# Values of two channel blocks side by side: a criss-cross aggregation worked in pairs of blocks

## The chip, the cores and the metric

The kernel runs on one core of a Trainium2 chip. The time is device time of one launch in microseconds (us), and the fewer the better. Three runs gave 6103.81 to 6112.35 us, with a median of 6107.35 us.

## What is computed

The input is x, 8 images of 512 channels of 96 x 96 pixels in fp32. The first layer is a criss-cross attention: every pixel looks at its row and its column.

```
q, k, v = 1x1 convolutions of x (64, 64 and 512 channels)
e_row[i, y, x] = sum_c q[c, y, x] k[c, y, i]
e_col[i, y, x] = sum_c q[c, y, x] k[c, i, x]     (-1e30 where i == y)
attn = softmax over the 192 energies of a pixel
out = sum_i a_row[i, y, x] v[:, y, i] + sum_i a_col[i, y, x] v[:, i, x]
x1 = gamma * out + x
```

The second layer whitens x1: the channels form groups of 16. Over all images and pixels it takes the mean and the covariance of a group, mixes in 0.001 of the identity, factors it (Cholesky) and multiplies the centred channels by the inverse factor.

## The kernel before

The kernel is written engine by engine. Each engine has its own program and waits on semaphores, and each of SP and ScalarE (ACT) issues DMAs on a queue of its own. A loop runs over the 8 images `n`. Channels come in KC = 4 blocks of 128.

Within an image the first part computes q and k (24 steps), the energies and their exponentials, and the values v in NT = 36 tiles of 256 pixels. TensorE multiplies (L867), ScalarE writes the high fp16 half of a value tile into `vbuf` (`values_high`, L463), VectorE its low half (`values_low`, L660), and ScalarE stores the tile to `v_dram` (`store_v`, L469). Meanwhile ScalarE puts x plus the bias of blocks 0 and 1 into the accumulators `qk[:, 0]` and `qk[:, 1]` (`residual`, L482).

The second part is the aggregation stage. It goes block by block. For block `cc` the accumulator is `qk[:, cc % 2]`, and there are 24 units: 12 groups of R = 8 rows, then 12 groups of 8 columns. For a unit SP loads a tile of values from `v_dram` into one of four places (`fetch_v` and `load_v`, L295 to L303): 96 partitions, 8 lines, and 512 B (128 channels, high and low half) for each pixel, 384 KB in all. `v_dram` is laid out as image, block, pixel, half, channel. So in a row tile each pixel is a piece of its own of 512 B, and in a column tile the 8 neighbours of a row lie side by side, 4 KB. The places are the two halves of `xt` and the two halves of `xs`, free after the last value tile. TensorE makes 24 matmuls per unit into one of three PSUM slots (L949), and VectorE adds the slot to the accumulator (L779). In the row form the update runs through both memories in order. In the column form it reads PSUM in order and steps through the accumulator in SBUF by 384 B.

After its 24 units a block goes to memory and into its Gram matrix. ScalarE stores the accumulator in six pieces to `y_dram` (L593). In 18 banks of 512 pixels TensorE turns it by transposes (L959), ScalarE casts a high part (L599), VectorE makes the low part (L783), and TensorE multiplies (`products`, L969 and L971). VectorE adds the sums to `gram_sb` (L787, L789).

The accumulators of blocks 2 and 3 are filled from x by SP in six pieces of 768 KB each (`load_residual`, L305): the pieces of block cc + 1 are issued between the row tiles of block cc, four of them behind the first four tiles, each when the previous block in that accumulator has been turned and stored. All six count on one semaphore, and when it is full ScalarE adds the bias to the whole accumulator by one instruction (L588).

The order of SP's queue within the stage is that of its program: tiles, in between the residual pieces, then the next image's x (L276). Each of its DMAs waits in that order. On ScalarE the order is bias, then stores and casts of the block.

The last part, after all images, factors the covariances and passes once over `y_dram` (L992).

## Time and profile before

| | |
|---|---|
| median of three runs | 6107.35 us |
| the profiled execution | 6093.91 us |
| its span, first to last instruction | 6092.2 us |
| mean granted clock of TensorE, share of full | 0.875 |
| TensorE matmuls busy | 5178.8 us (85%) |
| VectorE busy | 3296.3 us (54%) |
| ScalarE busy | 2142.0 us (35%) |
| moved by DMA | 1314.73 MB in 844,167 packets |

The busy times are sums over the whole span, and matmuls are pipelined, so 85% does not say that TensorE is the limit everywhere. The stages of an image have different limits. The rows further down cut the span into stretches; in them a DMA share of 1 means that all 16 DMA engines were busy all the time, and the clock column is TensorE's granted clock as a share of 2.4 GHz, a mixture of its two levels. Such a row names the stretch, its length, the busy time of TensorE's matmuls, its weight loads, VectorE, ScalarE and GpSimd, then clock, DMA share and GB/s; image 0's stretches come as rows, columns and Gram products of blocks 0 to 3.

### The profile page before, as it was taken

The numbers are of one execution on the slowest core, as the hardware profiler recorded it, in microseconds if no ns is written. First come the engines' busy times: TensorE is split into PE (matmuls) and PEld (weight loads), VectorE is DVE, ScalarE is ACT, GpSimd is POOL, SyncE is SP. The second block draws the span as 40 slices with busy tenths as digits, with TensorE's granted clock in tenths as the row PEclk, the third lists the DMA queues.
The fourth block names the chain that finished last, engine by engine and source line by source line (L and its number), as shares of the span: only waits on it lengthen the run. The fifth ranks groups of instructions, "written<-read, shape, count | busy, mean of one in ns | idle before, by whom it ended". The sixth has DMA issues, their size and how long they took to land.

```text
span 6092.2 us, 120968 instructions
## 1 busy us (share of the span) xinstructions
PE 5178.8 (85%) x41538; PEld 4207.9 (69%) x41538; DVE 3296.3 (54%) x3879; ACT 2142.0 (35%) x3231; POOL 1247.3 (20%) x1067
## 2 busy tenths in 40 slices
PE   8987899879987898789977998789978997857777
PEld 6777687767777677767776777768776777723333
DVE  6446653666456744666366645674367635633333
ACT  3432245223522344224522353234422452222222
POOL 1530036002510054003600152004400360000000
PEclk8898979787988889787978799888978797889999
DMA  5468735983588636973597457863698358869999
GB/s 171 131 191 250 233 94 168 251 238 116 160 223 232 200 111 184 261 244 85 165 247 232 130 156 218 237 218 103 173 254 259 83 164 234 257 277 428 428 428 399
DMA packets 844167, 1314.73 MB, mean 216 GB/s; under 512 B 39744, under 2 KB 728416, under 8 KB 810976
## 3 DMA queue, kind: packets, MB, share of 16 engines
q1 hardware_dynamic: 635200, 832.78, 47.5%
q10 hardware_dynamic: 208544, 476.13, 20.7%
q8 instruction: 288, 4.72, 0.3%
q14 instruction: 135, 1.11, 0.1%
HBM read 836.34 MB, written 453.55 MB: 212 GB/s over the span
## 4 chain that ended last, share of the span: by engine, by line
issue 59%; PE 14%; POOL 13%; DMA 11%; POOLq 2%; DVE 1%; SPq 0%; ACT 0%; DVEq 0%; ACTq 0%
DMA att<-y_dram 9%; POOL xs L392 7%; PE pair L907 5%; POOL pbuf L400 5%; PE bank L907 3%; PE bank L992 1%; PE pair L992 1%; DMA xt<-v_dram 1%; PE pair L867 1%; PE pair L949 1%; DVE att L724 1%; PE gram_ps L969 1%; POOLq L400 1%; POOLq L391 1%; PE bank L959 0%
## 5 line engine op out<-in xcount | busy, mean ns | idle before, releaser
L867 PE MATMUL pair<-wv_hi,xs 128*128 128x512 f32 x4608 | 1514.1, 400 | 114.5 <-POOL xs L392 89.0
L392 POOL TENSOR_TENSOR xs<-xt,xs 128x512 fp32r<-128x512 f32 x576 | 769.1, 1344 | 3362.5 <-ACT xs L450 3361.6
L867 PEld LDWEIGHTS pair<-wv_hi,xs 128*128 128x128 f32 x4608 | 875.5, 190 | 353.8 <-POOL xs L392 137.4
L660 DVE SCALAR_TENSOR_TENSOR vbuf<-pair,cst,vbuf 128x512 f16<-128x512 f32 x576 | 405.8, 746 | 1030.9 <-ACT vbuf L463 1030.3
L867 PE MATMUL pair<-wv_lo,xs 128*128 128x512 f32 x2304 | 909.9, 395 | 0.0
L779 DVE SCALAR_TENSOR_TENSOR qk<-pair,cst,qk 128x768 f32 x512 | 684.1, 1355 | 388.7 <-PE pair L949 385.6
L599 ACT ACTIVATE ytr<-bank,cst 128x512 f16<-128x512 f32 x384 | 263.2, 688 | 1159.1 <-PE bank L959 1158.8
L450 ACT CAST xs<-xt 128x512 fp32r<-128x512 f32 x576 | 376.6, 656 | 736.4 <-DMA xt<-x 427.6
L949 PE MATMUL pair<-att,xt 96*128 96x96 f16 x6144 | 400.9, 240 | 204.5 <-DMA xt<-v_dram 120.6
L876 PE MATMUL bank<-att,wqk 128*128 128x384 f32 x1536 | 515.9, 498 | 44.5 <-issue 44.5
L949 PEld LDWEIGHTS pair<-att,xt 96*128 96x128 f16 x6144 | 370.6, 118 | 221.7 <-issue 149.2
L992 PE MATMUL bank<-att,vbuf 128*128 128x384 f32 x768 | 335.7, 519 | 211.4 <-DMA att<-y_dram 163.9
L836 DVE TENSOR_SCALAR att<-pair,cst 128x384 f32<-128x384 f32 x384 | 237.2, 618 | 476.9 <-DMA out<-att 332.9
L867 PEld LDWEIGHTS pair<-wv_lo,xs 128*128 128x128 f32 x2304 | 438.1, 190 | 82.4
L876 PEld LDWEIGHTS bank<-att,wqk 128*128 128x128 f32 x1536 | 297.5, 195 | 252.8 <-issue 61.8
L949 PE MATMUL pair<-att,xs 96*128 96x96 f16 x6144 | 392.3, 235 | 84.0 <-DMA xs<-v_dram 75.8
L949 PEld LDWEIGHTS pair<-att,xs 96*128 96x128 f16 x6144 | 360.0, 116 | 102.5 <-issue 56.4
L779 DVE SCALAR_TENSOR_TENSOR qk<-bank,cst,qk 128x768 f32 x256 | 344.4, 1345 | 144.8 <-PE bank L949 144.0
L680 DVE TENSOR_REDUCE xmax<-att 128x1536 f32 x192 | 332.3, 1751 | 153.3 <-DMA att<-x 115.3
L907 PE MATMUL pair<-qk 64*96 64x96 f16 x3072 | 380.5, 300 | 9.4 <-DVE vbuf L660 7.4
L622 ACT ACTIVATE att<-bank,cst 128x384 f32<-128x384 f32 x384 | 209.9, 579 | 506.1 <-DMA out<-att 416.9
L992 PEld LDWEIGHTS bank<-att,vbuf 128*128 128x128 f32 x768 | 126.3, 189 | 377.9 <-issue 286.6
(139 smaller groups left out, 7362.0 us busy)
## 6 DMA issues: line engine op xcount, KB each, us to landing
att<-x SPq DMA_DIRECT2D x192, 768.0 KB, 5.8
xt<-x SPq DMA_DIRECT2D x288, 512.0 KB, 4.5
v_dram<-vbuf ACTq DMA_DIRECT2D x288, 512.0 KB, 5.2
xt<-v_dram SPq DMA_DIRECT2D x384, 384.0 KB, 5.1
xs<-v_dram SPq DMA_DIRECT2D x384, 384.0 KB, 5.4
y_dram<-qk ACTq DMA_DIRECT2D x192, 768.0 KB, 6.3
att<-y_dram SPq DMA_DIRECT2D x128, 1152.0 KB, 17.8
out<-att ACTq DMA_DIRECT2D x128, 1152.0 KB, 19.2
```

The lines of the kernel that those rows point to most:

```text
L392: pool.tensor_tensor(xs[:, q, 1, :, :], xt[:, u, :, q::SUB], xs[:, q, 0, :, :].bitcast(F32), ALU.subtract).then_inc(xs_lo, 1)
L400: pool.tensor_tensor(pstage[:, v, :, :], att_lines[:, ds(l, RT), :], factor[:, ds(l, RT)].unsqueeze(2).broadcast_to([H, RT, H]), ALU.mult) ...
L450: nc.scalar.copy(xs[:, q, 0, :, :], xt[:, u, :, q::SUB]).then_inc(xs_hi, 1)
L599: nc.scalar.activation(ytr_slots[u][:, :, 0:P], turn_ps[u].rearrange("p (s c) -> p s c", c=P), ACT.Copy, scale=y_up).then_inc(bank_high, 1)
L660: last = nc.vector.scalar_tensor_tensor(vout[:, u, :, q, 1, :], pair[:, u, q, :].rearrange("p (k c) -> p k c", c=P), v_up, vout[:, u, :, q ...
L680: nc.vector.tensor_reduce(xmax[:, ds(j * QS + u, 1)], xq[:, u, :, :], AX.XY, ALU.max, apply_absolute_value=True).then_inc(x_seen, 1)
L779: nc.vector.scalar_tensor_tensor(dst, agg_lines(u), v_down, dst, ALU.mult, ALU.add).then_inc(pair_free, 1)
L867: last = nc.tensor.matmul(pair[:, u, q, :], lhs, rhs, start=i == 0, stop=i == len(terms) - 1)
L876: last = nc.tensor.matmul(bank[:, u % 2, 0:TQ], wqk[:, k, :], xq[:, u, k, :], start=k == 0, stop=k == KC - 1)
L907: last = nc.tensor.matmul(agg_lines((e + 2) % 3)[0:H, r, :], qk_line(q, o, l), qk_line(k, o, l), start=i == 0, stop=i == 2)
L949: last = nc.tensor.matmul(agg_lines(a % 3)[:, r, :], vin[v][0:H, r, vh * P:(vh + 1) * P], att_parts[:, a * R + r, ah, :], start=i == 0, st ...
L992: nc.tensor.matmul(dst, wmat[:, cc, :], fy[:, u, (2 * b + e) * FB:(2 * b + e + 1) * FB], start=True, stop=True).then_inc(fin_ready[e], 1)
```

## The change

1. `v_dram` holds blocks in pairs: image, pair, pixel, block of the pair, half, channel. A pixel of a pair is 1 KB, and a column tile's run of 8 neighbours is 8 KB. The stores of value tiles go in runs of 2 KB in place of 1 KB, and the instructions of `values_high` and `values_low` take another order of the same elements.
2. The stage goes by pairs. A tile serves two units, one for each block. There are 24 tiles of 768 KB per pair, in four places: a new buffer `vnew`, all of `xt`, all of `xs`, and `vbuf`. For the first pair the four tiles are fetched as the places become free: the first into `vnew` when ten stores of each half of `vbuf` have landed, the last into `vbuf` when all have.
3. A column unit's update goes through the accumulator in runs of 8 neighbours and reads PSUM with a step of one line (128 fp32).
4. After the 48 units of a pair, the stores of both accumulators are issued in the first half of one run of 36 banks of Gram products.
5. The residual of blocks 2 and 3 is loaded within the Gram products of the first pair, behind the first four tiles of the second pair. Each piece has a semaphore of its own. ScalarE adds the bias piece by piece within the second half of those Gram products (the last three pieces behind them), and VectorE's row updates wait for their piece.

The diff, cut to its core:

```diff
-    v_dram = nc.dram_tensor("v_dram", [N, KC, HW, 2, P], F16)
+    v_dram = nc.dram_tensor("v_dram", [N, NP, HW, 2, 2, P], F16)
...
+        vnew = ctx.enter_context(nc.sbuf_tensor("vnew", [P, 2 * R * 2 * P], F16))
...
+        vin = [place.rearrange("p (r l h c) -> p r l h c", r=R, l=2, h=2) for place in (vnew[:, :], xt_flat, xs_flat, vbuf[:, :])]
...
 SP
+                def load_v(k, o, g, v):
+                    sp.wait_ge(pair_ready, (g + v) * 2 + n * PAIR_READY + (READY_A + k * UNITS_A + o * 2 * NG - 2 * VB + 2))
+                    fetch_v(k, o, g + v, v)
...
+                sp.wait_ge(v_stored[0], n * (8 * NT) + (160 + 16))
+                sp.wait_ge(v_stored[1], n * (8 * NT) + (160 + 16))
+                fetch_v(0, 0, 0, 0)
+                sp.wait_ge(xs_lo, n * UNITS + UNITS)
+                sp.wait_ge(biased, n * BIASED + (4 + NT - V_FIRST))
+                fetch_v(0, 0, 1, 1)
+                sp.wait_ge(unit_read, n * UNITS + (UNITS + 4))
+                fetch_v(0, 0, 2, 2)
+                for u in range(2):
+                    sp.wait_ge(v_stored[u], n * (8 * NT) + (8 * NT + 16))
+                fetch_v(0, 0, 3, 3)
+                for k in range(NP):
+                    if k > 0:
+                        for v in range(VB):
+                            load_v(k, 0, 0, v)
                         for u in range(2):
+                            for p in range(YP):
+                                sp.wait_ge(bank_ready, n * BANK_USES + (BANK_G + u * NB + p * 3 + 5))
+                                sp.wait_ge(y_stored[u][p], n * (NP * 16) + 32)
+                                sp.dma_start(qk[:, u, p * Y_PIECE:(p + 1) * Y_PIECE],
+                                             x_px[n, :, 2 + u, p * Y_PIECE:(p + 1) * Y_PIECE]).then_inc(acc_loaded[u][p], 16)
+                    with sp.Fori(1, NG // VB) as g:
+                        for v in range(VB):
+                            load_v(k, 0, g * VB, v)
+                    with sp.Fori(0, NG // VB) as g:
+                        for v in range(VB):
+                            load_v(k, 1, g * VB, v)
...
 ScalarE
+                def add_bias(u, p):
+                    act.wait_ge(acc_loaded[u][p], n * 16 + 16)
+                    piece = qk[:, u, p * Y_PIECE:(p + 1) * Y_PIECE]
+                    nc.scalar.activation(piece, piece, ACT.Identity, bias=out_bias[:, 2 + u:3 + u]).then_inc(acc_biased[u], 1)
+
+                for k in range(NP):
+                    act.wait_ge(pair_free, n * PAIR_USES + (PAIR_A + 2 + (k + 1) * UNITS_A))
+                    for cu in range(2):
+                        cc = 2 * k + cu
+                        for p in range(YP):
+                            if cu == 0:
+                                for u in range(2):
+                                    act.dma_start(y_dram[n, 2 * k + u, :, p * Y_PIECE:(p + 1) * Y_PIECE],
+                                                  qk[:, u, p * Y_PIECE:(p + 1) * Y_PIECE]).then_inc(y_stored[u][p], 16)
+                            for u in range(3):
...
+                            if k == 0 and cu == 1:
+                                add_bias(0, p)
+                                if p >= YP // 2:
+                                    add_bias(1, p - YP // 2)
+                    if k == 0:
+                        for p in range(YP // 2, YP):
+                            add_bias(1, p)
...
 VectorE
+                            for u in range(NG):
+                                cu = u % 2
+                                l = (j * (NG // 2) + u // 2) * R
+                                dve.wait_ge(pair_ready, n * PAIR_READY + j * NG + (READY_A + k * UNITS_A + o * TILES + u + 1))
+                                if k > 0 and o == 0:
+                                    dve.wait_ge(acc_biased[cu], n * YP + j * (YP // 2) + (u // 4 + 1))
+                                dst = acc4[:, cu, ds(l, R), :] if o == 0 else acc4[:, cu, :, ds(l, R)]
+                                lines = agg_lines(u % 3) if o == 0 else agg_lines(u % 3).rearrange("p r y -> p y r")
+                                nc.vector.scalar_tensor_tensor(dst, lines, v_down, dst, ALU.mult, ALU.add).then_inc(pair_free, 1)
...
 TensorE
+                    for a in range(UNITS_A):
+                        t, cu = divmod(a, 2)
+                        v = t % VB
...
+                        for r in range(R):
+                            for i, (vh, ah) in enumerate(((1, 0), (0, 1), (0, 0))):
+                                last = nc.tensor.matmul(agg_lines(a % 3)[:, r, :], vin[v][0:H, r, cu, vh, :],
+                                                        att_parts[:, t * R + r, ah, :], start=i == 0, stop=i == 2)
...
-    nc = bacc.Bacc("TRN2", target_bir_lowering=False, num_devices=1)
+    nc = bacc.Bacc("TRN2", target_bir_lowering=False, num_devices=1, dynamic_dma_scratch_size=4096)
```

Here NP = 2 pairs, VB = 4 places, TILES = 24 and UNITS_A = 48 units per pair.

## Rows read from the trace of the kernel before

**Rows 1.** Busy time by stretch, sum over the eight aggregation stages (last line).

```profile
sum 2232.52, PE 1773.48 PEld 1651.89 DVE 1458.01 ACT 521.23 POOL 0.00; mean PE 221.69 PEld 206.49 DVE 182.25 ACT 65.15 POOL 0.00
```

**Rows 2.** Image 0, by stretch: us, engines' busy us (instructions), clock, DMA share, GB/s.

```profile
402.71:425.71 23.00, 19.31 (x306) 18.74 (x307) 12.19 (x12) 0.00 (x0) 0.00 (x0) 0.72 0.87 202
425.71:447.71 22.00, 14.47 (x275) 13.32 (x271) 19.27 (x13) 0.00 (x0) 0.00 (x0) 0.89 0.98 231
447.71:470.24 22.53, 22.07 (x235) 19.88 (x236) 14.03 (x20) 12.27 (x18) 0.00 (x0) 0.88 1.01 345
470.24:494.94 24.70, 17.38 (x274) 16.35 (x270) 12.20 (x13) 0.00 (x0) 0.00 (x0) 0.72 1.05 245
494.94:521.40 26.46, 19.07 (x288) 18.51 (x288) 19.66 (x13) 7.99 (x1) 0.00 (x0) 0.74 0.72 196
521.40:542.98 21.58, 20.47 (x216) 18.46 (x216) 14.12 (x20) 12.38 (x18) 0.00 (x0) 0.92 0.97 342
542.98:573.89 30.91, 18.70 (x288) 17.75 (x288) 12.22 (x13) 0.00 (x0) 0.00 (x0) 0.72 0.85 211
573.89:598.45 24.56, 17.67 (x288) 17.11 (x288) 19.07 (x12) 7.98 (x1) 0.00 (x0) 0.79 0.81 205
598.45:619.35 20.90, 19.66 (x235) 18.00 (x236) 13.94 (x21) 12.16 (x18) 0.00 (x0) 1.00 0.69 250
619.35:639.40 20.05, 15.62 (x279) 14.87 (x276) 12.20 (x13) 0.00 (x0) 0.00 (x0) 0.83 0.87 204
639.40:660.50 21.10, 15.05 (x288) 13.88 (x284) 19.02 (x12) 0.00 (x0) 0.00 (x0) 0.92 0.70 184
660.50:682.33 21.83, 20.44 (x216) 18.18 (x216) 14.08 (x21) 12.28 (x18) 0.00 (x0) 0.92 0.98 353
```

**Rows 3.** L949 on TensorE: idle before it (us, times) until these.

```profile
  DMA xt<-v_dram: 198.9, 144
  DMA xs<-v_dram: 99.1, 122
```

**Rows 4.** Timeline of TensorE, block 2's first units: start us, us, what, idle before.

```profile
547.87 4.02 PE L949 MATMUL pair<-att,xt 96*128 96x96 f16 x48 [5.54 <-issue]
551.69 1.41 PE L949 MATMUL bank<-att,xs 96*128 96x96 f16 x24
552.94 1.18 PE L949 MATMUL pair<-att,xs 96*128 96x96 f16 x24
553.96 1.18 PE L949 MATMUL pair<-att,xt 96*128 96x96 f16 x24
```

**Rows 5.** DMA queues 622 to 634 us, row tiles: packets, MB, share of 16 engines.

```profile
q1 hardware_dynamic: 5073, 2.54, 95.3%
```

**Rows 6.** The same, 640 to 652 us: column tiles.

```profile
q1 hardware_dynamic: 824, 2.88, 93.3%
```

**Rows 7.** The same, 200 to 390 us: stores of values.

```profile
q10 hardware_dynamic: 15548, 15.43, 22.9%
```

**Rows 8.** The same, 5450 to 6050 us: stores of the final pass.

```profile
q10 hardware_dynamic: 15672, 128.40, 50.6%
```

**Rows 9.** L779 on VectorE, 404 to 426 us (rows): ns min/median/max.

```profile
L779 DVE SCALAR_TENSOR_TENSOR qk<-pair,cst,qk x8: 1017/1018/1019, 405.0 to 423.7; 128x768 f32 x8
```

**Rows 10.** The same, 426 to 448 us (columns).

```profile
L779 DVE SCALAR_TENSOR_TENSOR qk<-pair,cst,qk x8: 1593/1689/1720, 426.3 to 444.4; 128x768 f32 x8
```

**Rows 11.** Groups on VectorE, 5330 to 5425 us: busy us, mean ns, idle before.

```profile
L797 DVE TENSOR_TENSOR qk<-qk 32x256 f32<-32x256 f32 x1 | 0.6, 574 | 0.0
...
L796 DVE TENSOR_TENSOR qk<-qk 32x256 f32<-32x256 f32 x1 | 0.4, 411 | 16.1 <-DMA qk<-gram_dram 16.1
```

**Rows 12.** Timeline of VectorE, start of block 0's Gram products.

```profile
449.71 0.75 DVE L783 SCALAR_TENSOR_TENSOR ytr<-bank,cst,ytr 128x512 f16<-128x512 f32 x1 [2.01 <-ACT ytr L599]
```

**Rows 13.** DMA queues 600 to 619 us: stores of block 2.

```profile
q10 hardware_dynamic: 863, 4.71, 61.6%
```

**Rows 14.** L588 on ScalarE: ns min/median/max.

```profile
L588 ACT ACTIVATE qk<-qk,cst x16: 7978/7982/7992, 495.4 to 5222.5; 128x9216 f32<-128x9216 f32 x16
```

More of the change, by code:

```diff
@@ L119, in criss_cross_whitening_kernel @@
         cst = sb("cst", [P, 26])
[L121 to L124 removed]
+        vout = vbuf[:, :].rearrange("p (u k s l h c) -> p u k s l h c", u=2, k=NP, s=SUB, l=2, h=2)
+        xt_flat = xt[:, :, :, :].bitcast(F16).rearrange("p u k t -> p (u k t)")
+        xs_flat = xs[:, :, :, :, :].bitcast(F16).rearrange("p u h k c -> p (u h k c)")
+        vin = [place.rearrange("p (r l h c) -> p r l h c", r=R, l=2, h=2) for place in (vnew[:, :], xt_flat, xs_flat, vbuf[:, :])]
+        VB = len(vin)
         xq = att[:, 0, 0:QS * KC * TQ].rearrange("p (u k t) -> p u k t", u=QS, k=KC)
@@ L214, in criss_cross_whitening_kernel @@
         staged = sem("staged")
-        acc_loaded = [sem(f"acc_loaded{u}") for u in range(2)]
+        acc_loaded = [[sem(f"acc_loaded{u}_{p}") for p in range(YP)] for u in range(2)]
+        acc_biased = [sem(f"acc_biased{u}") for u in range(2)]
         y_stored = [[sem(f"y_stored{u}_{p}") for p in range(YP)] for u in range(2)]
@@ L658, in values_low @@
                     dve.wait_ge(v_high, n * NT + t + 1)
-                    for q in range(SUB):
+                    for k in range(NP):
                         last = nc.vector.scalar_tensor_tensor(
-                            vout[:, u, :, q, 1, :], pair[:, u, q, :].rearrange("p (k c) -> p k c", c=P), v_up,
-                            vout[:, u, :, q, 0, :], ALU.mult, ALU.subtract)
+                            vout[:, u, k, :, :, 1, :], pair[:, u, :, k * 2 * P:(k + 1) * 2 * P].rearrange("p s (l c) -> p s l c", l=2), v_up,
+                            vout[:, u, k, :, :, 0, :], ALU.mult, ALU.subtract)
                     last.then_inc(pair_free, 1)
@@ new lines, in _, with turn, products @@
+                with pe.Fori(0, NP) as cp:
+                    for a in range(UNITS_A):
+                        t, cu = divmod(a, 2)
+                        v = t % VB
+                        if a == 0:
+                            pe.wait_ge(bank_free, n * BANK_USES + (BANK_G + 2))
+                        if cu == 0:
+                            pe.wait_ge(v_loaded[v], n * (NP * TILES // VB * 16) + cp * (TILES // VB * 16) + (t // VB + 1) * 16)
+                        if a < 3:
+                            pe.wait_ge(pair_free, n * PAIR_USES + cp * UNITS_A + (PAIR_A + 2))
+                            pe.wait_ge(bank_free, n * BANK_USES + cp * (2 * NB) + (BANK_G + 2))
+                        else:
+                            pe.wait_ge(pair_free, n * PAIR_USES + cp * UNITS_A + (PAIR_A + a))
+                        for r in range(R):
+                            for i, (vh, ah) in enumerate(((1, 0), (0, 1), (0, 0))):
+                                last = nc.tensor.matmul(agg_lines(a % 3)[:, r, :], vin[v][0:H, r, cu, vh, :],
+                                                        att_parts[:, t * R + r, ah, :], start=i == 0, stop=i == 2)
+                        last.then_inc(pair_ready, 1)
+                    def turn(b):
+                        cu, c = divmod(b, NB)
+                        if b == 0:
+                            pe.wait_ge(pair_free, n * PAIR_USES + cp * UNITS_A + (PAIR_A + 2 + UNITS_A))
+                        pe.wait_ge(bank_free, n * BANK_USES + cp * (2 * NB) + (BANK_G + max(b, 2)))
+                        for s in range(SB):
+                            last = nc.tensor.transpose(turn_ps[b % 3][:, s * P:(s + 1) * P],
+                                                       qk[:, cu, (c * SB + s) * P:(c * SB + s + 1) * P], ident[:, :])
+                        last.then_inc(bank_ready, 1)
+                    def products(b):
+                        cu, c = divmod(b, NB)
+                        if c == 0:
+                            pe.wait_ge(gram_added, n * KC + cp * 2 + (cu + 1))
+                        pe.wait_ge(bank_free, n * BANK_USES + cp * (2 * NB) + (BANK_G + b + 3))
+                        for s in range(SB):
+                            nc.tensor.matmul(gram_ps[:, 0:GC], ytr_slots[b % 3][:, s, 0:P], ytr_slots[b % 3][:, s, :],
+                                             start=c == 0 and s == 0, stop=False, skip_group_check=True)
+                            last = nc.tensor.matmul(gram_ps[:, 2 * P:GC], ytr_slots[b % 3][:, s, P:2 * P], ytr_slots[b % 3][:, s, 2 * P:GC],
+                                                    start=False, stop=c == NB - 1 and s == SB - 1, skip_group_check=True)
+                        last.then_inc(ytr_free, 1)
+                    turn(0)
+                    turn(1)
+                    for b in range(2 * NB):
+                        if b + 2 < 2 * NB:
+                            turn(b + 2)
+                        products(b)
```

161 lines of the change are left out of this document (33 added, 128 removed).

## The prediction

> **What bounds the kernel now.** First the stretches of the eight aggregation stages: each of the 8 images spends 279 us on average in the stage that the change rewrites, 2,232 us of the span in all [rows 1]. The rest of an image (projections, energies) and the final pass keep their instructions, apart from the form of the stores of the values; I leave them alone. Then image 0 cut into its twelve stretches, rows, columns and Gram products of four blocks [rows 2]. The column to read is the DMA share: the row stretches run at 0.85 to 1.05, the columns of blocks 1 to 3 only at 0.70 to 0.81, the Gram products at about 1 except block 2's, 0.69, which has no residual to load. TensorE is often at half its clock there (0.72 is a mixture of 1.2 and 2.4 GHz) while it waits for tiles: before its aggregation matmuls it waited 198.9 + 99.1 = 298 us for values [rows 3]. So the stage is bound by the transfers, and in the columns about equally by VectorE.
>
> Work of the DMA engines in image 0, share times length over the twelve stretches, is 244.4 us of 279.6; up to the last Gram products it is 223.0 of 257.8, 34.8 us idle. Of these the columns hold 18.8, block 2's Gram products 6.5 and its rows 4.6; there TensorE also waits 5.54 us at the turn of its loop [rows 4].
>
> **Layout of the values.** A row tile was 768 pieces of 512 B, a column tile 96 of 4 KB; a pair's row tile is 768 of 1 KB, its column tile 96 of 8 KB, for two blocks. Where only such pieces flow, 512 B cost 95.3% of 12 us of 16 engines over 2.54 MB / 512 B, 36.9 ns [rows 5]; 4 KB cost 93.3% over 2.88 MB / 4 KB, 254 ns [rows 6]. The straight line through both gives 68 ns for 1 KB and 502 ns for 8 KB. The cheapest bounds are a 1 KB store over 128 partitions, 22.9% of 190 us over 15.43 MB, 46 ns [rows 7], and the 9 KB stores of the final pass, 50.6% of 600 us over 128.40 MB / 9,216 B, 349 ns or 310 for 8 KB [rows 8]; the dearest is no gain per byte, 74 and 508. I take the line, since its rows are the same tensor over the same 96 partitions. In time of all 16 engines a row tile then costs 3.26 us in place of 2 x 1.77, a column tile 3.01 in place of 2 x 1.53. Per image, 24 row and 24 column tiles: 24 x 0.28 + 24 x 0.04 = 7.7 us less. SP issues 48 tile loads an image in place of 96. The stores of the values go from 1 KB to 2 KB pieces; by the line they can only gain, and I price that at nothing, since their queue is busy 22.9% of the time [rows 7].
>
> That the larger pieces should not reach the final pass's rate has a rule beside it: the Trainium skill, "SBUF — State Buffer", section "Door 1: The DMA port swizzle", says that partitions 0 to 63 reach only 8 of the 16 ports. With its 27.2 GB/s a port, 512 of a tile's 768 KB could not land in under 2.4 us (an estimate from that page); by this alone 24 x (3.05 - 2.4) = 16 us an image could go from the columns, against 1 by the line.
>
> **VectorE's update.** As many instructions, 96 an image. The row form takes 1.02 us [rows 9]. The column form, 1.69 us, steps 384 B through SBUF for reading and writing [rows 10]. It now goes through SBUF in runs of 8 elements, and reads PSUM with a step of 512 B, which no row shows. Lower bound: the row form, 1.02. Upper: SBUF's price of a stepped read, (574 - 411) ns over 256 elements = 0.64 ns each [rows 11], over 768 makes 1.51. It may be dearer (a rival below). I take 1.3; anything up to 1.5 gives the same sum, since a column tile feeds two units per 3.01 us. Matmuls keep their number: a unit starts every 1.02 us at full clock, every 1.91 at half [rows 4]; half clock is slower than the supply of 1.5 to 1.6, but eight units are buffered.
>
> **Gram products and order.** Blocks join in pairs: 36 banks in a run. Four Gram stretches sum to 86.8 us, so two are 43.4; one start less saves the 2.0 us that VectorE waits there [rows 12]: 41.4. The y stores of a pair, 2 x 61.6% of 19 us = 23.4 us [rows 13], are all issued by ScalarE in the first half. The residual of blocks 2 and 3 (12 pieces) is now loaded entirely in the first Gram products, behind four prefetched tiles on SP's queue and ahead of the fifth; a piece waits for its store and its bank, and behind it on SP wait the next tiles. On ScalarE the one bias instruction of 7.98 us [rows 14] becomes six, at least 1.33 each, and each waits for its piece; behind it stand the casts of the next banks, so TensorE's turns, VectorE's low parts and the next residual pieces. In the last three groups of the second block two biases and three casts (2 x 1.33 + 3 x 0.69) need 4.7 us where 3.1 is the pace, and DMA work of some 63 us (three of the four prefetched tiles, some 9; 23.4 of stores; 30 of residual, whose 9.4 MB I take at a quarter above the stores' price) stands against 41.4: the first Gram products become longer, to about 55 us. I cost this at nothing beyond the sum, because the transfers are the longer chain; without this cover it is 14 us. The turn of TensorE's loop, 5.54 us, falls into the same debt.
>
> **The sum,** per image. DMA work 244.4 - 7.7 = 236.7. Under the last Gram products lie 23.4 of stores and 9.7 of the next image's loads (0.98 x 21.83 - 11.7): 33.1, and 203.6 remain ahead. Before the stage starts three tiles of 3.26 are fetched in place of four of 1.77: 2.7 less, 200.9. Idle I set at 15: 3 at the start, where the fourth tile waits for the last stores, 2 for the last tile's matmuls, 10 in columns at half clock. Then 200.9 + 15 + 41.4 = 257.3 against 279.6: 22.3 less, eight times 178 us. The profiled execution took 6093.9 (span 6092.2) and would take 5916; the median of the runs is 13.4 higher, so 6107.4 - 178, rounded to **5930**.
>
> **Rivals.**
> 1. **The pieces are cheap.** If 1 KB costs 56 ns and 8 KB 406 (halfway to the bounds), tiles cost 2.7 and 2.4 and work falls by 35, not 7.7; with 10 us of idle back as VectorE's and TensorE's share the gain is 40 an image: 5790. For it speaks that 128-partition rows reach these prices; against it that no 96-partition row does. At both bounds the engines' own pace would be left, 48 x 1.02 + 48 x 1.3 + 83 = 194 an image, near 5430.
> 2. **The column update stays at 1.69 us.** Columns then take the 94.1 us of [rows 2] in place of the 82 that the sum holds (72 and 10 idle): 10 us gained an image, 6025.
> 3. **The idle time stays.** The waits for residual pieces on SP and ScalarE open as much as the old ones did, 34.8 in place of 15: 2.5 us an image, 6087. For it: two queues now have a wait ahead of everything else. Against: tiles lie four deep, twice the bytes.
> 4. **Slower: the stepped PSUM read is dear.** It decides from 2.2 us on, (82 + 22.3) / 48. At three times SBUF's price an element costs 1.92 ns more: 2.5 us, 48 x 2.5 = 120 us of columns, 15.5 us an image lost, 6231. For it: the only stepped reads of VectorE in the trace do cost more. Against: they are SBUF's. The Trainium skill, "PSUM — Partial Sum Buffer", section "Specifications (TRN2)", gives PSUM lines of 8 bytes and says any non-contiguous pattern slows matmuls significantly; it speaks of matmuls, and no run here shows it for VectorE's reads.
>
> **How the numbers follow.** Forecast 0.50, rival 1 0.15, rival 2 0.17, rival 3 0.09, rival 4 0.09. The range of 5760 to 6090 takes in the forecast with idle between 0 and 30, rivals 2 and 3 and over half of rival 1; it leaves out rival 4, some of rival 3 and the far end of rival 1. About 0.2%, 12 us, is what a measurement of this kernel can tell from no change. Faster: forecast, rivals 1 and 2, and a part of 3: 0.84. Within 0.2%: 0.06. Slower: 0.10.
>
> **What would show it.** Right: the column form of the update at or below 1.5 us; 1 KB pieces near 68 ns and 8 KB near 500 with a DMA share near 1 from the first row tile to the last column tile; the first Gram products longer than the second; a stage of about 257 us. Wrong: a column form over 2 us; a share well under 0.9 in the rows of the second pair, with TensorE waiting on the bias of a piece; pieces at half these prices.

## The result, and the profile after

The changed kernel takes 6035.05 us (median of 4 runs, 6031.24 to 6046.61), against 6109.85 for the kernel before beside it (4 runs): a ratio of 0.9877, 95% interval [0.9851, 0.9903]. That is 75 us faster where 178 were forecast. The profiled execution took 6046.61, 47.3 less than that of before; it lies 11.6 above the median of its kernel, that of before 15.9 below the median here.

From the page of the changed kernel, its span, two groups (busy us, mean ns, idle before) and an issue row (last column: median us to landing); behind them, from the page of before, the same group of TensorE and the same issue row:

```profile
span 6044.9 us, 118776 instructions
...
L877 PE MATMUL pair<-wv_hi,xs 128*128 128x512 f32 x4608 | 1514.2, 400 | 210.1 <-POOL xs L390 184.7
...
L788 DVE SCALAR_TENSOR_TENSOR qk<-pair,cst,qk 128x768 f32 x512 | 519.9, 1017 | 392.5 <-PE pair L959 388.3
...
xt<-x SPq DMA_DIRECT2D x288, 512.0 KB, 5.1
```

```profile
L867 PE MATMUL pair<-wv_hi,xs 128*128 128x512 f32 x4608 | 1514.1, 400 | 114.5 <-POOL xs L392 89.0
...
xt<-x SPq DMA_DIRECT2D x288, 512.0 KB, 4.5
```

L788 is the update: rows and columns are one line now, all at 1.02 us. L877 (L867 before) is outside the aggregation: TensorE's first matmuls of the value projections. GpSimd makes the low part of x that they read. They waited 89.0 us for it before and wait 184.7 now, and the loads of x that feed them land in 5.1 us by median, 4.5 before.

The sum line over the eight aggregation stages of the changed kernel, as [rows 1]:

```profile
sum 2104.85, PE 1606.65 PEld 1493.70 DVE 1212.89 ACT 523.81 POOL 0.00; mean PE 200.83 PEld 186.71 DVE 151.61 ACT 65.48 POOL 0.00
```

2232.52 became 2104.85: the stages gave 127.7 us, 16.0 an image. The span fell by 47.3 only, so 80.4 us, 10 an image, were lost outside the stages, where the change stores the values in another form, takes their casts in another order and fetches the first tiles at other times.

Image 0 in its six stretches, rows, columns and Gram products of each pair, columns as in [rows 2]:

```profile
413.20:454.30 41.10, 31.87 (x580) 30.94 (x581) 24.25 (x24) 0.00 (x0) 0.00 (x0) 0.84 1.05 222
454.30:492.90 38.60, 26.45 (x576) 24.74 (x574) 24.39 (x24) 0.00 (x0) 0.00 (x0) 1.00 1.02 240
492.90:549.40 56.50, 42.93 (x432) 37.59 (x432) 27.25 (x40) 36.19 (x45) 0.00 (x0) 0.88 0.97 365
549.40:592.50 43.10, 31.44 (x578) 30.38 (x579) 24.00 (x24) 5.12 (x4) 0.00 (x0) 0.84 0.87 189
592.50:632.70 40.20, 29.63 (x576) 27.98 (x576) 24.25 (x25) 0.00 (x0) 0.00 (x0) 0.92 0.85 201
632.70:674.83 42.13, 38.02 (x432) 34.27 (x432) 27.47 (x41) 24.18 (x36) 0.00 (x0) 1.00 0.87 338
```

Share times length over the first five stretches is 209.0 us of DMA work in 219.5, so 10.5 are idle, where [rows 2] had 34.8. The share counts packets that overlap more than once and passes 1 in two of these stretches, so the line between work and idle time is a rough one. The first Gram products take 56.5 us, the second 42.1. The stage starts at 413.20 where it started at 402.71: the loss ahead of it is in plain view.

What the tiles cost, from the transfers of the changed kernel in 429 to 447 us (row tiles) and in 469 to 482 us (column tiles): packets, MB, share of 16 engines, over 100% where packets overlap:

```profile
q1 hardware_dynamic: 4011, 4.03, 110.9%
...
q1 hardware_dynamic: 455, 3.20, 100.5%
```

By the prediction's way of reckoning, 110.9% of 18 us of 16 engines over 4.03 MB / 1 KB is 81 ns a piece, and 100.5% of 13 us over 3.20 MB / 8 KB is 535 ns; forecast were 68 and 502. By bytes, a row tile of 786,432 B takes 3.5 us at 4.03 MB in 18 us, a column tile 3.2 at 3.20 MB in 13. Reckoned by bytes in the same way, two tiles of before take 3.7 us in rows (2.54 MB in 12 us, [rows 5]) and 3.3 in columns (2.88 MB in 12 us, [rows 6]).

The turn from pair 0 to pair 1 in slices of 5 us (columns as above), and TensorE's timeline there:

```profile
545.00:550.00 5.00, 3.18 (x37) 2.47 (x34) 2.75 (x5) 4.17 (x4) 0.00 (x0) 0.93 0.47 150
550.00:555.00 5.00, 1.85 (x24) 1.85 (x25) 0.00 (x0) 4.52 (x4) 0.00 (x0) 0.76 0.04 14
555.00:560.00 5.00, 5.00 (x73) 5.00 (x71) 2.77 (x3) 0.00 (x0) 0.00 (x0) 0.56 0.27 70
```

```profile
548.58 0.17 PE L981 MATMUL gram_ps<-pbuf 128*128 128x2 f16 x1
553.15 4.02 PE L959 MATMUL pair<-att,vnew 96*128 96x96 f16 x48 [4.41 <-issue]
556.97 2.12 PE L959 MATMUL bank<-att,xt 96*128 96x96 f16 x24
558.89 1.41 PE L959 MATMUL pair<-att,xt 96*128 96x96 f16 x24
```

From 550 to 555 us the transfers stand at a share of 0.04 while all four tiles of the next pair lie in memory: SP can fetch a fifth only when TensorE has read the first, TensorE is late from the long Gram products and from the turn of its loop, and it begins near half clock (0.56 granted from 555 to 560 us; 48 matmuls in 4.02 us). SP issues the fifth tile at 557.42 us. By the shares, 11.1 of these 15 us are idle.

### The profile page after: what moved, and what is told of

It reads as the page before. It is cut to its first block, busy times and chain, and to the rows that moved or that the text cites. A ratio compares the mean times of both kernels' runs of the same rounds, so it can differ in the third digit from the quotient of the medians.

```text
span 6044.9 us, 118776 instructions
## 1 busy us (share of the span) xinstructions
PE 5014.7 (83%) x41538; PEld 4051.1 (67%) x41538; DVE 3044.1 (50%) x3879; ACT 2134.1 (35%) x3311; POOL 1244.3 (21%) x1067
## 4 chain that ended last, share of the span: by engine, by line
issue 59%; PE 13%; POOL 12%; DMA 11%; POOLq 2%; DVE 1%; SPq 0%; ACT 0%; DVEq 0%; ACTq 0%
DMA att<-y_dram 9%; POOL xs L390 7%; PE pair L917 5%; POOL pbuf L398 5%; PE bank L917 3%; PE bank L1002 1%; PE pair L1002 1%; PE pair L877 1%; DMA vbuf<-v_dram 1%; DVE att L731 1%; POOLq L398 1%; PE pair L959 1%; DMA xt<-v_dram 0%; PE gram_ps L979 0%; POOLq L389 0%
## 5 line engine op out<-in xcount | busy, mean ns | idle before, releaser
L877 PE MATMUL pair<-wv_hi,xs 128*128 128x512 f32 x4608 | 1514.2, 400 | 210.1 <-POOL xs L390 184.7
L877 PEld LDWEIGHTS pair<-wv_hi,xs 128*128 128x128 f32 x4608 | 875.5, 190 | 450.0 <-POOL xs L390 234.5
L877 PE MATMUL pair<-wv_lo,xs 128*128 128x512 f32 x2304 | 909.3, 395 | 0.0
L599 ACT ACTIVATE ytr<-bank,cst 128x512 f16<-128x512 f32 x384 | 257.3, 685 | 1440.1 <-PE bank L969 1426.2
L788 DVE SCALAR_TENSOR_TENSOR qk<-pair,cst,qk 128x768 f32 x512 | 519.9, 1017 | 392.5 <-PE pair L959 388.3
L877 PEld LDWEIGHTS pair<-wv_lo,xs 128*128 128x128 f32 x2304 | 438.5, 190 | 82.4
L793 DVE SCALAR_TENSOR_TENSOR ytr<-bank,cst,ytr 128x512 f16<-128x512 f32 x384 | 281.4, 749 | 279.7 <-ACT ytr L599 275.9
L979 PE MATMUL gram_ps<-ytr 128*128 128x258 f16 x1536 | 275.3, 279 | 134.0 <-DVE ytr L793 133.0
L917 PEld LDWEIGHTS pair<-qk 64*96 64x96 f16 x3072 | 370.4, 215 | 14.1 <-DVE vbuf L667 8.4
L788 DVE SCALAR_TENSOR_TENSOR qk<-bank,cst,qk 128x768 f32 x256 | 260.3, 1017 | 152.0 <-PE bank L959 150.6
L461 ACT ACTIVATE vbuf<-pair,cst 128x1024 f16<-128x1024 f32 x288 | 319.0, 1108 | 32.8 <-PE pair L877 32.8
```

Source lines behind the costliest of these rows:

```text
L461: nc.scalar.activation(vout[:, u, :, :, :, 0, :], pair[:, u, :, :].rearrange("p s (k l c) -> p k s l c", k=NP, l=2), ACT.Identity, scale=v ...
L788: nc.vector.scalar_tensor_tensor(dst, lines, v_down, dst, ALU.mult, ALU.add).then_inc(pair_free, 1)
L793: nc.vector.scalar_tensor_tensor(ytr_slots[u][:, :, P:2 * P], turn_ps[u].rearrange("p (s c) -> p s c", c=P), y_up, ytr_slots[u][:, :, 0:P] ...
L877: last = nc.tensor.matmul(pair[:, u, q, :], lhs, rhs, start=i == 0, stop=i == len(terms) - 1)
L917: last = nc.tensor.matmul(agg_lines((e + 2) % 3)[0:H, r, :], qk_line(q, o, l), qk_line(k, o, l), start=i == 0, stop=i == 2)
```

## The experiments

Differences "against the changed kernel" are those of the medians. The runs were not all taken together, and the kernel before had medians of 6106 to 6116 us beside them, so some 10 us of such a difference say nothing. The change's own parts are taken first, then the turn between the pairs, then the price of a tile.

**Stores of values in 1 KB pieces.** The store of one tile of values (512 KB in runs of 2 KB) becomes two DMAs of 256 KB in runs of 1 KB; the counts of the waits follow.

```diff
...
-                    act.dma_start(v_tile[n, ds(t * P, P), :, :],
-                                  vout[:, u, :, :, :, :, :].rearrange("p k s l h c -> p k (s l h c)")).then_inc(v_stored[u], 16)
+                    for s in range(SUB):
+                        act.dma_start(v_tile[n, ds(t * P, P), s, :, :],
+                                      vout[:, u, :, s, :, :, :].rearrange("p k l h c -> p k (l h c)")).then_inc(v_stored[u], 16)
```

> The changed kernel, its value tiles stored in 1 KB pieces again (two DMAs per tile), the rest of the layout kept. Theory A: pieces of 2 KB on ScalarE's queue take turns with the 1 KB pieces of the x loads, so every second x load lands 0.9 us later (5.4 in place of 4.5 us), and the projection stretch of an image is 10 us longer than before. Then the x loads land in 4.5 us again, image 0's aggregation starts near 403 us in place of 413.2, and the time falls by about 80 us, to 5955. Rival: the delay comes from the new order of the value casts or from the early tile fetch; then the start stays near 413 and the time near 6035.

5964.36 us, ratio to the kernel before 0.9759 [0.9745, 0.9773], against the changed kernel -71. From its page, and its sum line over the eight stages:

```profile
L878 PE MATMUL pair<-wv_hi,xs 128*128 128x512 f32 x4608 | 1515.0, 400 | 129.9 <-POOL xs L390 104.5
...
xt<-x SPq DMA_DIRECT2D x288, 512.0 KB, 4.5
```

```profile
sum 2091.27, PE 1614.71 PEld 1504.72 DVE 1213.70 ACT 523.46 POOL 0.00; mean PE 201.84 PEld 188.09 DVE 151.71 ACT 65.43 POOL 0.00
```

The loads of x are back at 4.5 us and TensorE's wait at 104.5. Outside the stages the span is 5955.8 - 2091.27 = 3864.5, against 3859.7 before and 3940.1 in the changed kernel: all but 5 of the 80 us are the form of the stores. The order of the casts and the early tiles stayed as they are in the changed kernel, so they are not the cause. But this edit changed two things, the pieces and the size of one DMA, so the next run parts them.

**Two DMAs, pieces of 2 KB.** The same two DMAs of 256 KB, cut by pair of blocks, so that the pieces stay at 2 KB.

```diff
...
+                    for k in range(NP):
+                        act.dma_start(v_tile[n, ds(t * P, P), k, :],
+                                      vout[:, u, k, :, :, :, :].rearrange("p s l h c -> p (s l h c)")).then_inc(v_stored[u], 16)
```

> The changed kernel, the store of a tile of values in two DMAs of 256 KB as in the run with 1 KB pieces, but cut by pair of blocks, so that the pieces stay at 2 KB. It parts the two things that the run with 1 KB pieces changed together. Theory A (the length of the pieces on the store's queue delays the loads of x between them): nothing gained, 6025 to 6045, x loads landing in about 5 us by median. Rival G (the size of one DMA does it): as with 1 KB pieces, 5955 to 5975, x loads back at 4.5 us.

5967.92 us, ratio 0.9743 [0.9719, 0.9767]. The long piece alone is not the cause, then. The load of x and the store that is issued some 0.1 us behind it, in 310.5 to 316.5 us of the changed kernel, ahead, and in 307.9 to 313.9 and again in 321 to 327 us of this run, behind: KB each, us to landing:

```profile
xt<-x SPq DMA_DIRECT2D x1, 512.0 KB, 5.4
v_dram<-vbuf ACTq DMA_DIRECT2D x1, 512.0 KB, 5.2
```

```profile
xt<-x SPq DMA_DIRECT2D x1, 512.0 KB, 4.3
v_dram<-vbuf ACTq DMA_DIRECT2D x2, 256.0 KB, 4.0
...
xt<-x SPq DMA_DIRECT2D x1, 512.0 KB, 5.0
v_dram<-vbuf ACTq DMA_DIRECT2D x2, 256.0 KB, 4.6
```

At the same place the load lands in 4.7 us in the kernel before (306.5 to 312.5 us) and in the run with 1 KB pieces (307.5 to 313.5). Over the whole of this run the loads are back near 4.5 us, and TensorE's wait for GpSimd's low parts is again short:

```profile
xt<-x SPq DMA_DIRECT2D x288, 512.0 KB, 4.6
...
PE pair L878 <- POOL xs L390: 109.1, 163, 2.7
```

Outside the stages this run's span is 5970.8 - 2101.73 = 3869.1. The runs below that edit the changed kernel, the two with added series left aside, fall into the same two groups: 3931 to 3941 us with the store of 512 KB in 2 KB pieces, 3863 to 3867 with two stores of 256 KB, whatever else was edited.

So four forms stand side by side: 512 KB in 1 KB pieces (before, wait 89.0), 256 KB in 1 KB (104.5), 256 KB in 2 KB (109.1), 512 KB in 2 KB (184.7). Only the last delays the loads of x enough to reach TensorE; outside the stages the other three lie within 10 us of each other. That the slow landing of x carries the loss fits all four, but is argued from the times and not from a run that delays x alone. Why both halves are needed is not shown.

**The new column update in the kernel before.** Nothing else changed.

```diff
-                                dst = acc4[:, cu, ds(l, R), :] if o == 0 else acc4[:, cu, :, ds(l, R)].rearrange("p y r -> p r y")
-                                nc.vector.scalar_tensor_tensor(dst, agg_lines(u), v_down, dst, ALU.mult, ALU.add).then_inc(pair_free, 1)
+                                dst = acc4[:, cu, ds(l, R), :] if o == 0 else acc4[:, cu, :, ds(l, R)]
+                                lines = agg_lines(u) if o == 0 else agg_lines(u).rearrange("p r y -> p y r")
+                                nc.vector.scalar_tensor_tensor(dst, lines, v_down, dst, ALU.mult, ALU.add).then_inc(pair_free, 1)
```

> The kernel before with the new column form alone (stepped read of PSUM, runs of 8 in the accumulator). Theory B: VectorE's update of 1.69 us set the pace of the old columns; then the update takes 1.02 us, the four column stretches fall from 94 us to about 80 (48 tiles of 1.65 us), and the time falls by 90 to 120 us, to about 6000. Rival: the tiles' arrival set the pace anyway; then it falls by 10 to 40 us, to 6070 to 6100.

6072.98 us, ratio 0.9937 [0.9924, 0.995]: 33 us less than the kernel before. The update in the columns of block 0 (ns min/median/max), as [rows 10] before:

```profile
L780 DVE SCALAR_TENSOR_TENSOR qk<-pair,cst,qk x6: 1017/1018/1019, 428.5 to 441.2; 128x768 f32 x6
```

384 column updates shorter by 0.67 us are 257 us of VectorE's time, and 33 come out, as the rival had it (6070 to 6100) and not as theory B had: VectorE's waits for TensorE ahead of the update grow from 529.6 us to 744.5, and TensorE's for tiles do not shrink (298 us before, 307 now). The columns were bound by the tiles as well.

**The old column update in the changed kernel.** The reverse.

```diff
-                                dst = acc4[:, cu, ds(l, R), :] if o == 0 else acc4[:, cu, :, ds(l, R)]
-                                lines = agg_lines(u % 3) if o == 0 else agg_lines(u % 3).rearrange("p r y -> p y r")
+                                dst = acc4[:, cu, ds(l, R), :] if o == 0 else acc4[:, cu, :, ds(l, R)].rearrange("p y r -> p r y")
+                                lines = agg_lines(u % 3)
```

> The changed kernel with the old column form alone. Theory B: the update takes 1.69 us, two units 3.4 us for a tile that comes every 3.25, and with the half clock the columns go from 40 to 45 us a pair: 60 to 90 us slower than the changed kernel, 6100 to 6125. Rival (only the tiles' arrival counts): 6035 to 6055.

6067.69 us, ratio 0.9935 [0.992, 0.9951], 33 more than the changed kernel: the same number from the other side, though between the two times expected. In the columns of pair 0:

```profile
L788 DVE SCALAR_TENSOR_TENSOR qk<-pair,cst,qk x16: 1651/1718/1857, 457.4 to 493.0; 128x768 f32 x16
```

Of the 75 us of the change, 33 are the column update; the rest is what the pairs give in the stage less what the stores take. What of that comes from larger pieces, from two blocks to a tile or from fewer starts, no run separates.

**Biases behind the banks.** All twelve bias instructions of pair 0 come behind the last bank of its Gram products, so that no cast stands behind a piece that has not landed.

```diff
-                            if k == 0 and cu == 1:
-                                add_bias(0, p)
-                                if p >= YP // 2:
-                                    add_bias(1, p - YP // 2)
                     if k == 0:
-                        for p in range(YP // 2, YP):
-                            add_bias(1, p)
+                        for p in range(YP):
+                            for u in range(2):
+                                add_bias(u, p)
```

> The changed kernel with all twelve bias pieces behind the first pair's Gram products in ScalarE's order, in place of the second half of them. Theory C: the waits for residual pieces in front of the casts stretch the Gram products from 42 to 56 us until all transfers are done, and then the transfers idle for about 11 us until the second pair frees its first tile. Then the Gram products take 42 to 44 us, the debt of the transfers is paid beside the second pair's first units, and an image is 8 to 12 us shorter: 5940 to 5970. Rival: the rows of the second pair grow by as much as the Gram products shrink, since the residual's last pieces come no earlier: 6020 to 6045.

5960.04 us, ratio 0.9753 [0.9736, 0.9771], against the changed kernel -75. The Gram products of pair 0 and the rows of pair 1 in image 0, two slices at the turn, and the sum line over the eight stages:

```profile
493.62:534.56 40.94, 37.63 (x432) 34.45 (x432) 27.80 (x40) 26.00 (x37) 0.00 (x0) 1.00 1.02 381
534.56:581.39 46.83, 28.53 (x577) 27.14 (x578) 23.88 (x24) 16.24 (x11) 0.00 (x0) 0.89 1.08 275
...
545.00:550.00 5.00, 5.00 (x117) 5.00 (x115) 4.39 (x5) 5.00 (x5) 0.00 (x0) 0.96 1.06 263
550.00:555.00 5.00, 2.41 (x58) 2.27 (x55) 2.24 (x3) 4.25 (x3) 0.00 (x0) 1.00 1.12 221
...
sum 2024.23, PE 1596.06 PEld 1495.62 DVE 1218.20 ACT 531.62 POOL 0.00; mean PE 199.51 PEld 186.95 DVE 152.28 ACT 66.45 POOL 0.00
```

The Gram products fall from 56.5 to 40.9 us; the rows behind them grow by 3.7 only, with the transfers at 1.06 and 1.12 where they stood at 0.47 and 0.04. The residual and the biases now lie beside those rows, and tiles are fetched meanwhile.

**Both edits: stores of 1 KB and biases behind the banks.**

```diff
...
+                    for s in range(SUB):
+                        act.dma_start(v_tile[n, ds(t * P, P), s, :, :],
...
+                        for p in range(YP):
+                            for u in range(2):
+                                add_bias(u, p)
```

> The changed kernel with the 1 KB stores and with the bias pieces behind the Gram products, both. They act in different stretches (projections; first Gram products and the rows behind). If theories A and C are both right, their gains of 71 and 75 us add up: 5880 to 5900. Rival (both only move the same debt of the transfers): 5920 to 5960.

5877.34 us, ratio 0.9612 [0.9599, 0.9625], against the changed kernel -158, where the two alone gave 71 and 75: within what such differences can tell they add up, as losses in different stretches do.

**TensorE's pair loop written out.** The program holds both pairs; nothing turns.

```diff
-                with pe.Fori(0, NP) as cp:
+                for cp in range(NP):
```

> The changed kernel with TensorE's loop over the two pairs written out, so that it does not turn between the first pair's Gram products and the second pair. Theory C: the turn of 5.5 us lies in the gap in which the transfers idle, so it is worth 5.5 us an image: about 44 us, 5990. Rival (my prediction's claim that the turn falls into the transfers' debt): no difference, 6025 to 6045.

5971.27 us, ratio 0.9774 [0.976, 0.9787], against the changed kernel -64. TensorE's first matmuls of pair 1, and two slices of 5 us at the same place:

```profile
549.75 0.17 PE L981 MATMUL gram_ps<-pbuf 128*128 128x2 f16 x1
549.78 2.20 PE L959 MATMUL pair<-att,vnew 96*128 96x96 f16 x48
551.82 1.18 PE L959 MATMUL bank<-att,xt 96*128 96x96 f16 x24
...
545.00:550.00 5.00, 4.43 (x48) 3.77 (x47) 2.29 (x4) 3.81 (x6) 0.00 (x0) 0.79 0.35 101
550.00:555.00 5.00, 5.00 (x122) 5.00 (x120) 4.27 (x6) 5.00 (x4) 0.00 (x0) 1.00 0.55 189
```

TensorE does not stop, and the clock granted from 550 to 555 us is 1.00: 2.20 and 1.18 us for what took 4.02 and 2.12. The idle time of 4.41 us and these 2.76 us are 7.2 us an image, 57 in all, which is most of the 64 and more than theory C's 44, which had counted the stop alone. The first tile of the new pair is read that much sooner, and the hole in the transfers halves: 5.5 us idle by the shares from 545 to 555, and none from 555 to 560 (1.12).

**All three edits.**

```diff
...
+                    for s in range(SUB):
+                        act.dma_start(v_tile[n, ds(t * P, P), s, :, :],
...
+                            for u in range(2):
+                                add_bias(u, p)
...
+                for cp in range(NP):
```

> The 1 KB stores, the bias pieces behind the Gram products and the loop written out. With the bias behind, the transfers are busy past the turn (the residual lands until 550 us, tiles are fetched from 545 us), so the turn is covered now: 0 to 15 us less than with the first two alone. Rival (the turn counts by itself): 44 us less.

5856.38 us, ratio 0.9578 [0.9565, 0.9592]: 21 less than with two edits, not 64, and a little over the 0 to 15 expected. With the biases out of the way most of the turn lies beside transfers, as the prediction had thought of it from the start. This version beats both kernels, by 254 and 179 us.

**The price of a tile by its partitions.** Eight series of eight loads behind the last output of the changed kernel; they take nothing away.

```diff
...
+            for i, tile in enumerate(series):
+                for g in range(8):
...
+                    sp.dma_start(dst, source).then_inc(priced, 16)
+                sp.wait_ge(priced, (i + 1) * 8 * 16)
```

> The changed kernel with eight series of eight loads each behind its final pass, on SP alone, nothing else running: row tiles of a pair (96 partitions, 1 KB pieces), column tiles of a pair (96, 8 KB), half row tiles (96, 512 B), half column tiles (96, 4 KB), 128 partitions with 1 KB, 128 with 8 KB, 64 partitions with 8 KB at partitions 0 to 63, and the same at 32 to 95. Theory D: the number and place of the partitions set the rate, not the piece: 96 partitions stay near 240 GB/s at 4 KB and at 8 KB (3.25 us a pair's column tile), 128 reach 400 or more, and 64 partitions move nearly twice as fast at 32 to 95 as at 0 to 63. Rival (the prediction's straight line): 8 KB over 96 partitions at 260 GB/s or more, and 64 partitions alike at both places. The series add about 150 us at the end.

One run, 6193.63 us with the series in it. Transfers inside each series, in this order: 96 partitions in pieces of 1 KB, 8 KB, 512 B and 4 KB; 128 partitions in pieces of 1 KB and 8 KB; 64 partitions in pieces of 8 KB, at 0 to 63 and at 32 to 95:

```profile
DMA packets 3781, 3.79 MB, mean 237 GB/s; under 512 B 79, under 2 KB 3781, under 8 KB 3781
...
DMA packets 667, 4.68 MB, mean 246 GB/s; under 512 B 96, under 2 KB 96, under 8 KB 96
...
DMA packets 4450, 2.23 MB, mean 223 GB/s; under 512 B 93, under 2 KB 4450, under 8 KB 4450
...
DMA packets 648, 2.27 MB, mean 252 GB/s; under 512 B 94, under 2 KB 94, under 8 KB 648
...
DMA packets 6255, 6.31 MB, mean 350 GB/s; under 512 B 96, under 2 KB 6255, under 8 KB 6255
...
DMA packets 827, 5.99 MB, mean 428 GB/s; under 512 B 96, under 2 KB 96, under 8 KB 96
...
DMA packets 448, 2.88 MB, mean 206 GB/s; under 512 B 96, under 2 KB 96, under 8 KB 96
...
DMA packets 416, 2.71 MB, mean 387 GB/s; under 512 B 85, under 2 KB 85, under 8 KB 85
```

Over 96 partitions every piece from 512 B to 8 KB moves at 223 to 252 GB/s; over 128 they reach 350 and 428. The same 512 KB in the same pieces, from the same source, go at 206 GB/s into partitions 0 to 63 and at 387 into 32 to 95. So the place of the partitions can set the rate, and over 96 of them larger pieces had next to nothing to give. The Trainium skill, "SBUF — State Buffer", section "Door 1: The DMA port swizzle", has partitions 0 to 63 on 8 of 16 ports and a port at 27.2 GB/s, 218 GB/s in all for those and 435 for the whole; the 206, 387 and 428 of this run agree with it. The 2.4 us for a column tile that the prediction worked out from that page as a floor were not reached: 3.2. So what holds 96 partitions at 223 to 252 GB/s stays open; column tiles also step through their source, which the 8 KB series over 128 and 64 do not, and that was not tested by itself. (Row tiles gather one run of memory, as the 1 KB series over 128 does, and still go at 237 for its 350.)

**Tiles in two loads, priced and applied.** If the partitions set the rate, another order of them might balance it. First the price alone: column tiles in one load, in two (partitions 32 to 95, then 0 to 31) and in three, and row tiles in the same forms.

```diff
+            cuts = [[(0, H)], [(32, H), (0, 32)], [(0, 32), (64, H), (32, 64)]]
```

> The changed kernel, with six series of eight tile loads on SP's queue behind its last output, each series ended before the next begins: column tiles of 768 KB in one load of 96 partitions, then in two loads (partitions 32 to 95, then 0 to 31), then in three (0 to 31, 64 to 95, 32 to 63), and the same three for row tiles. Theory D (the partitions that are being written set the rate): in the run before, 512 KB over partitions 32 to 95 went in 1.33 us and 512 KB over 0 to 63 in 2.54 us, which makes 1.27 for 256 KB over 0 to 31; loads that are served one after the other then take about 2.6 us a column tile in place of 3.16, and row tiles gain in the same measure (3.4 to about 2.9). Rival F: the engines mix the packets of the loads that wait in the queue, so the order of partitions changes nothing: 3.1 to 3.2 and 3.3 to 3.5 in every form.

One run, 6219.62 us. Transfers inside the six series, columns in one, two and three loads, then rows (the column tile in one load went at 246 in the run before and goes at 235 here, so a few per cent say nothing):

```profile
DMA packets 611, 4.23 MB, mean 235 GB/s; under 512 B 95, under 2 KB 95, under 8 KB 95
...
DMA packets 832, 5.15 MB, mean 234 GB/s; under 512 B 203, under 2 KB 203, under 8 KB 203
...
DMA packets 920, 5.02 MB, mean 228 GB/s; under 512 B 307, under 2 KB 307, under 8 KB 307
...
DMA packets 4434, 4.45 MB, mean 234 GB/s; under 512 B 96, under 2 KB 4433, under 8 KB 4433
...
DMA packets 5157, 5.07 MB, mean 221 GB/s; under 512 B 203, under 2 KB 5157, under 8 KB 5157
...
DMA packets 5156, 4.97 MB, mean 226 GB/s; under 512 B 303, under 2 KB 5156, under 8 KB 5156
```

Then the two loads in the version with all three edits.

```diff
...
-                    sp.dma_start(vin[v][0:H].rearrange("p r l h c -> p r (l h c)"),
-                                 (v_rows, v_cols)[o][n, k, :, ds(g * R, R), :]).then_inc(v_loaded[v], 16)
+                    for lo, hi in ((32, H), (0, 32)):
+                        sp.dma_start(vin[v][lo:hi].rearrange("p r l h c -> p r (l h c)"),
+                                     (v_rows, v_cols)[o][n, k, lo:hi, ds(g * R, R), :]).then_inc(v_loaded[v], 16)
```

> All three edits (stores of 1 KB, biases behind the banks, TensorE's pair loop written out), and every tile of values loaded in two pieces, partitions 32 to 95 and then 0 to 31, by two loads of SP. Theory D: a tile costs 0.5 to 0.6 us less, 48 tiles an image are 24 to 29 us of transfers, of which a part is lost to VectorE's pace (two updates of 1.02 us a tile) and to TensorE at half clock: 12 to 25 us an image, 100 to 200 us less than 5856, 5660 to 5760. Rival F: no cheaper tiles, and 48 loads more on SP's queue: 5850 to 5880.

5854.93 us, ratio 0.9587 [0.9555, 0.9618]: the same as without it. Theory D falls here and rival F's time comes out: cutting a tile by its partitions changes nothing, and 221 to 235 GB/s is what 96 partitions from 0 on get in that run, however they are cut. That the engines mix the loads that wait, the rival's reason, is not shown. Other places for the tiles were not tried.

## Why the prediction was right and wrong

The direction was right, and the gain forecast was over twice the gain measured. Of the 178 us, 128 came in the stage; 80 went outside it. That 6035 lies in the range is luck: it falls beside rival 2's 6025, whose cause did not occur, and the loss that brought it there is in no term and no rival.

- **The step that failed most** is the sentence on the stores of the values: "by the line they can only gain, and I price that at nothing, since their queue is busy 22.9% of the time". The price was 10 us an image, 80 in all, and two other forms of the same store take some 70 back; with the stores in 1 KB pieces the change gives 142 us (5964.36 beside 6106.21). A queue that is busy a fifth of the time says what the stores cost themselves, not what they do to another queue's loads that are issued just ahead of them. The step "the rest of an image ... I leave them alone" hid it: the trace of before has the wait of TensorE for GpSimd (89 us) that shows these loads have no slack.
- **The straight line of prices** promised 0.28 us a row tile and 0.04 a column tile, 7.7 an image. By bytes in the stage the tiles gain about 0.2 and 0.1, some 7 us an image; in the series a row tile gains 0.2 (237 GB/s for 223) and a column tile nothing (246 for 252), some 5 at most. So the gain was near what was drawn or a little under it, but the level was not: by share, 81 and 535 ns where 68 and 502 were forecast, and DMA work ahead of the last Gram products of 209.0 us in place of 200.9. The line's prices came from shares of 95.3% and 93.3% [rows 5, 6]; a queue that is always full shows 112% and 101.6% in the series of 1 KB and 8 KB pieces. A price by share grows with the packets that overlap, and does not carry over as a fixed cost.
- **The idle time** was taken at 15 and came to 10.5 by the shares, far from the 34.8 of rival 3. The size is near, the places are not: the prediction had it at the start, at the last tile and in the columns, and 11.1 us lie at the turn between the pairs, from 545 to 560 us, where it had none; shares above 1 elsewhere offset the rest. The sum of image 0 is then 209.0 + 10.5 + 42.1 = 261.6, where 200.9 + 15 + 41.4 = 257.3 was forecast: close, with errors of either sign.
- **"I cost this at nothing beyond the sum, because the transfers are the longer chain"**, of the biases that lengthen the first Gram products: their length was right (55 forecast, 56.5 measured), the cover was not. With four tiles in memory the transfers had nothing left to do at the turn (share 0.04), so the transfers were not the longer chain there, and the run with the biases behind the banks gave 75 us. The same holds for the turn of TensorE's loop, which "falls into the same debt": written out, it gave 64 us. Neither shows as an error of the sum, since idle time elsewhere was less than supposed. Once the biases are moved, the turn is indeed nearly covered (21 us).
- **The column update** was taken at 1.3 us with 1.02 as the lower bound; it is 1.02. With it rivals 2 and 4 fall. It is worth 33 us whichever way it is taken, from two runs. The Trainium skill, "PSUM — Partial Sum Buffer", section "Specifications (TRN2)", which stood beside rival 4, speaks of matmuls; this read of VectorE's pays nothing of the kind: with a step of 512 B through PSUM the update takes 1,017 ns, as in order.
- **Rival 1**, pieces far cheaper, fell: by bytes a tile takes 3.5 us in rows and 3.2 in columns, not 2.7 and 2.4.
- **Of the signs**, the update at or below 1.5 us and the longer first Gram products came. The share near 1 from the first row tile to the last column tile did not: it is 0.87 and 0.85 in the second pair.

The account: 178 forecast, less 80 for the stores, less 35 for the stage of image 0 (4.3 us: by the shares 8.1 more work, 4.5 less idle time and 0.7 more Gram products, a split as rough as the shares) makes 63; the mean stage gained 16.0 us where image 0's gained 18.0, 16 us less in all, which is the 47 of the profiled execution. The medians gained 75: the execution profiled was the slowest of its four, and that of before a fast one.

## What to carry to other kernels

A change of layout has two ends: price the store as it falls beside other queues' loads, above all where an engine already waits for those loads. A share of the DMA engines counts overlapping packets, so price a tile by bytes and time. Before larger pieces are counted as cheaper, measure whether the piece or the place sets the rate: here 96 partitions from 0 on moved 223 to 252 GB/s from 512 B to 8 KB. And a wait on a queue is covered only as long as the buffers ahead of it can take more; when they are full, the longest chain is that of the engine which must empty them.

## What the runs showed of the hardware

- For this update of VectorE's a read of PSUM in steps of 512 B costs nothing (1,018 ns by median, as in order), and a read and write of SBUF in steps of 384 B does (1,718 in the changed kernel with the old column form).
- Loads of the same 512 KB in 8 KB pieces move at 206 GB/s into partitions 0 to 63 and at 387 into 32 to 95; tiles over partitions 0 to 95 move at 223 to 252 with pieces from 512 B to 8 KB.
- A store of 512 KB in 2 KB pieces, issued just behind a load of 512 KB in 1 KB pieces on another queue, brings the load's median landing to 5.1 us; with 1 KB pieces it is 4.5, with 1 KB in halves of 256 KB 4.5, with 2 KB in halves 4.6.
- After the idle 4.41 us at the turn of its loop, TensorE's granted clock averaged 0.56 from 555 to 560 us (0.5 is 1.2 GHz), and the first 72 matmuls took 2.76 us more than without the turn: the slow start cost over half as much as the stop.
